# Eight-bit weights of a fused two-layer kernel: constants added and taken off, or a clipped weight times its ratio

## The chip, the cores and the metric

One Trainium2 chip; the program runs on 8 cores, each on its own four of the 32 sequences, with no exchange between them. The time is that of the slowest core in microseconds on the device. TensorE is called PE in the profile (PEld for its weight loads), VectorE DVE, ScalarE ACT, GpSimd POOL, SyncE SP.

## The reference

```python
x = x + xattn(layernorm(x), ctx, ctx, mask, w_q, w_k, w_v, w_o, b_o)   # 32 heads of 8, 8 groups, causal
x = x + bitnet_ffn(layernorm(x), w_gate, w_up, w_down, ln_weight)      # ternary weights, 8-bit activations
x = x + wkv(layernorm(x), ctx, w, u)                                   # a scan over 64 positions
x = x + fp8_ffn(layernorm(x), w_gating, w_linear)

def bit_linear(x, w):                  # activation_quant: 127 / max|x| per row; weight_quant: -1, 0, 1 by mean|w|
    return activation_quant(x) @ weight_quant(w).T
def bitnet_ffn(x, w_gate, w_up, w_down, ln_weight):
    h = silu(bit_linear(x, w_gate)) * bit_linear(x, w_up)
    return bit_linear(rms_norm(h, ln_weight), w_down)
def qdot(x, w):                        # both rounded to float8_e4m3fn
    return dot(x.astype(E4M3), w.astype(E4M3), preferred_element_type=bfloat16)
def fp8_ffn(x, w_gating, w_linear):
    return qdot(gelu(qdot(x, w_gating[0])) * qdot(x, w_gating[1]), w_linear)
```

x and ctx are (32, 64, 256) in float32; the hidden width is 1024. The change is about `w.astype(E4M3)`, the rounding of the three weights (gate, up and linear, 256 x 1024 each) of the last part.

## The kernel before

A core holds its 256 rows as two tiles of 128 rows (t = 0, 1). Each of the four parts has its letter in the names: a (attention), b (ternary feed-forward), c (scan), d (eight-bit feed-forward); w_ is work on weights. Each engine has a queue that is written out by hand: a list of calls such as `a_low(0, 2)` (tile 0, part 2), done in just that order. Between engines an instruction waits on counting semaphores (`E["w_mag"]`), and a waiting instruction holds up all that stand behind it in its queue. So the order of the calls is the schedule.

Loads: SyncE starts all large loads at the start, in the order x, queries' weights, context, constants, first eight-bit weight, the three ternary weights, the second and third eight-bit weight; each of the six is 1 MB, 128 x 2048 floats.

Attention: PE turns x, makes queries, keys and values, adds masks and scores (`a_scores`), VectorE takes maxima (`a_maxima`, L1041), PE makes the scores again by key (`a_scores_by_key`), ScalarE takes exponentials (`a_exp`, L845), VectorE splits off the low half (`a_low`, L1055), PE weighs the values. Ternary feed-forward: ScalarE sums |w| (`w_add_columns`), rounds (`w_round`, L860) and takes signs (`w_signs`, L864) in halves of 1024 columns; VectorE quantises (`b_integers`, `b_hidden_integers`, L1156), gates (`b_gated`, L1127) and adds the result to x (`b_sum`, L1160). A one-column GpSimd instruction takes each inverse root (`root`, `b_rms`). PE has products of zeros (`clock_...`) in its queue where it would be idle.

An eight-bit weight is rounded by adding a constant that depends on its power of two, and taking it off again. VectorE masks out the powers (`w_powers`, L1083: the upper 16 bits of each float, ANDed) and makes the constants (`w_constants`, L1087), in bfloat16, 2048 columns at a time. GpSimd adds (`w_put_on`, L315) and subtracts (`w_take_off`, L320) in pieces of 256 columns, eight per weight, into the bfloat16 weight `w8`. These 48 pieces are spread over the whole of GpSimd's queue, between the roots, the bias (`a_bias`), the rates of the scan (`rates`, L296 to L300) and its decays (`keeps`).

## Time and profile before

| | us |
|---|---|
| three runs: median (lowest to highest) | 90.3 (89.48 to 90.51) |
| the profiled execution: time | 88.95 |
| its span on the slowest core, first to last instruction | 87.4 |
| spans of the eight cores | 85.0 to 87.4 |
| busy: PE, DVE, POOL, ACT | 64.7, 68.6, 54.8, 48.7 |

The rows are of the slowest core of one execution. The 1.55 us between its time and its span lie outside the instructions. A row of a group gives how many instructions of a line and shape there are, their busy time and the mean of one; a row of the timeline merges neighbours of one kind (x5), with the idle time before them and what ended it in brackets.

### The profile page before, as it was taken

The page shows a single profiled execution, that of the slowest core. Times are in us where ns is not written, and L with a number is a line of the kernel's source. Part 1 is how long each engine was busy: PE and PEld are TensorE (multiplying, and loading weights), DVE is VectorE, ACT ScalarE, POOL GpSimd, SP SyncE. Part 2 cuts the span into 40 slices and gives each one's busy share as a digit, 9 for nine tenths or more (in the row PEclk, how much of TensorE's full clock was granted, in tenths as well). Part 3 has the DMA queues.
Part 4 walks back from the last instruction along what each step waited for, and adds up shares of the span by engine and source line. Part 5 has one row for each costly group of instructions (what it writes and reads, how often), then busy time and mean ns, then how long its engine had stood idle before and what let it go on. Part 6 is the DMA issues. An engine that isn't in the chain of part 4 may idle for free.

```text
span 87.4 us, 1618 instructions; the slowest of 8 cores (85.0 to 87.4 us)
## 1 busy us (share of the span) xinstructions
PE 64.7 (74%) x496; PEld 35.6 (41%) x496; DVE 68.6 (79%) x176; ACT 48.7 (56%) x88; POOL 54.8 (63%) x90
## 2 busy tenths in 40 slices
PE   1996698759699899986498949853394986829640
PEld 1333685325345676543142416332222315518330
DVE  0214334998979999999999989957899999999960
ACT  0623176679089999994998996086040019316110
POOL 6620100049999994999799999798440899690000
PEclk9999759995555555599999999999555579999999
DMA  0969999999999920000000000000000000000003
GB/s 0 176 183 287 312 319 341 334 326 310 338 302 356 356 90 0 0 0 0 0 11 0 0 0 0 0 0 0 0 0 0 0 4 8 0 0 0 0 16 104
DMA packets 2746, 9.12 MB, mean 104 GB/s; under 512 B 433, under 2 KB 1330, under 8 KB 1970
## 3 DMA queue, kind: packets, MB, share of 16 engines
q1 hardware_dynamic: 2304, 8.82, 32.6%
q10 hardware_dynamic: 434, 0.20, 0.8%
q8 instruction: 4, 0.07, 0.3%
q14 instruction: 4, 0.03, 0.1%
HBM read 8.75 MB, written 0.26 MB: 103 GB/s over the span
## 4 chain that ended last, share of the span: by engine, by line
DVE 34%; POOL 28%; PE 18%; DMA 6%; issue 6%; ACT 2%; SPq 1%; POOLq 1%; DVEq 0%; ACTq 0%
POOL raw L315 9%; POOL w L320 7%; DMA x_all<-in_x 6%; DVE late L1196 4%; POOL b_hw L325 3%; PE bank L548 3%; PE bank L455 2%; PE bank L553 2%; PE bank L567 2%; DVE w_const L1083 2%; PE bank L482 2%; POOL c_rs L287 2%; DVE soft L1055 2%; DVE soft L1211 2%; POOL bs L329 2%
## 5 line engine op out<-in xcount | busy, mean ns | idle before, releaser
L417 PE MATMUL bank<-zeros 128*128 128x512 bf16 x76 | 25.3, 473 | 2.2 <-POOL half L270 1.8
L315 POOL TENSOR_TENSOR raw<-raw,w_const 128x256 f32<-128x256 f32 x16 | 12.2, 772 | 1.2 <-DVE w_const L1087 1.2
L417 PEld LDWEIGHTS bank<-zeros 128*128 128x128 bf16 x76 | 8.2, 115 | 10.9 <-issue 7.8
L315 POOL TENSOR_TENSOR raw<-raw,q 128x256 f32<-128x256 f32 x8 | 5.1, 666 | 9.4 <-DVE q L1087 9.4
L320 POOL TENSOR_TENSOR w<-raw,w_const 128x256 bf16<-128x256 f32 x16 | 10.5, 671 | 0.1
L860 ACT ACTIVATE raw<-raw,winv 128x1024 f32<-128x1024 f32 x6 | 6.8, 1149 | 1.2 <-DVE winv L1076 1.2
L845 ACT ACTIVATE soft<-bank,pad_col 128x512 f32<-128x512 f32 x8 | 5.0, 682 | 2.8 <-PE bank L553 2.8
L853 ACT ACTIVATE tern<-raw 128x2048 bf16<-128x2048 f32 x3 | 5.7, 1916 | 1.4 <-DMA raw<-in_w_gate 0.8
L1055 DVE TENSOR_TENSOR soft<-soft 128x512 f16<-128x512 f32 x8 | 6.5, 845 | 0.0
L864 ACT ACTIVATE tern<-raw 128x1024 bf16<-128x1024 f32 x6 | 6.2, 1055 | 0.0
L320 POOL TENSOR_TENSOR w<-raw,q 128x256 bf16<-128x256 f32 x8 | 6.2, 789 | 0.0
L997 DVE BATCH_NORM_STATS2 a_st<-x_all 128x6 f32<-128x256 f32 x2 | 0.9, 427 | 6.6 <-DMA x_all<-in_x 6.6
L907 ACT ACTIVATE d_xT<-bank 128x256 fp8e4<-128x256 f32 x2 | 0.8, 384 | 8.3 <-PE bank L650 8.3
L667 PE MATMUL bank<-d_xT,w 128*128 128x128 fp8e4 x64 | 4.2, 219 | 1.4 <-POOL w L320 1.4
L337 POOL TENSOR_TENSOR late<-late,ctxT 128x256 f32<-128x256 f32 x2 | 2.1, 1048 | 4.8 <-DVE late L1189 4.8
L1041 DVE TENSOR_REDUCE nmx<-bank 128x8 f32<-128x512 f32 x8 | 4.9, 676 | 0.0
L614 PE MATMUL bank<-tern,b_qT 128*128 128x512 bf16 x16 | 3.8, 378 | 1.2 <-ACT b_qT L867 1.2
L667 PEld LDWEIGHTS bank<-d_xT,w 128*128 128x128 bf16 x64 | 3.8, 97 | 2.1 <-issue 1.9
L548 PE MATMUL bank<-cb 128*128 128x256 bf16 x16 | 4.1, 412 | 0.7 <-DVE cb L1047 0.7
L910 ACT ACTIVATE soft<-bank 128x256 bf16<-128x256 f32 x8 | 3.0, 382 | 2.5 <-PE bank L667 2.3
L518 PE MATMUL bank<-cb 128*128 128x512 bf16 x8 | 3.1, 424 | 1.4 <-DVE nmx L1041 0.9
L567 PEld LDWEIGHTS bank<-vbd,soft 128*128 128x128 bf16 (+1 forms) x96 | 3.4, 107 | 1.6 <-issue 1.4
(158 smaller groups left out, 161.7 us busy)
## 6 DMA issues: line engine op xcount, KB each, us to landing
raw<-in_w_gating SPq DMA_DIRECT2D x2, 1024.0 KB, 15.1
raw<-in_w_gate SPq DMA_DIRECT2D x1, 1024.0 KB, 12.7
raw<-in_w_up SPq DMA_DIRECT2D x1, 1024.0 KB, 14.5
raw<-in_w_down SPq DMA_DIRECT2D x1, 1024.0 KB, 17.8
raw<-in_w_linear SPq DMA_DIRECT2D x1, 1024.0 KB, 23.2
lnw<-in_ln_w SPq DMA_DIRECT2D x1, 512.0 KB, 23.7
tail<-in_w_tail SPq DMA_DIRECT2D x1, 418.0 KB, 19.2
cb<-in_consts_b SPq DMA_DIRECT2D x1, 384.0 KB, 6.6
```

The lines of the kernel that those rows point to most:

```text
L315: G.tensor_tensor(raw8[:, w, part], raw8[:, w, part], magic[w][:, part], ALU.add)._wait_ge(E["w_mag"], w + 1).then_inc(E["w_add"], 1)
L320: G.tensor_tensor(w8[:, w, part], raw8[:, w, part], magic[w][:, part], ALU.subtract)._wait_ge(E["w_add"], W_PARTS * w + h + 1).then_inc(E[ ...
L417: mm(bank[at][:], zeros[:, 0:P], zeros[:], start=True, stop=True)
L548: mm(score_bank(i)[:, gi * D:(gi + 1) * D], stat2[:, c + G4 * gi, :], mov2[:, t, :], start=(gi == 0), stop=False, skip_group_check=True)
L567: last = mm(bank[3 + t][:, j * 18:(j + 1) * 18], part[:, t, c, here], vbd[:, t, v, g, :, :].rearrange("p b d -> p (b d)"), start=(part is ...
L667: last = mm(bk[:, (2 * a + h) * P:(2 * a + h + 1) * P], wg8[:, a, i, (2 * j + h) * P:(2 * j + h + 1) * P], d_xT[:, t, i, :], start=(i == 0 ...
L845: A.activation(probs[:, t, c, :], score_bank(TILES * G4 + n)[:], ACT.Exp, bias=pad_col[:, t:t + 1], scale=SCALE)._wait_ge(E["a_st"], n + 1 ...
L853: A.activation(tern[:, w, :], raw[:, w, :], ACT.Abs, accum_out=asum[:, w:w + 1])._wait_ge(E[loaded], 16).then_inc(E["w_abs"], 1)
L860: A.activation(w_half(w_rnd, w, h), w_half(raw, w, h), ACT.Identity, bias=ROUND, scale=winv[:, w:w + 1])._wait_ge(E["w_inv"], w + 1).then_ ...
L864: A.activation(w_half(tern, w, h), w_half(w_rnd, w, h), ACT.Sign, bias=-ROUND)._wait_ge(E["w_rnd"], 2 * w + h + 1).then_inc(E["w_tern"], 1)
L1041: V.tensor_reduce(nmx[:, t, c * 8:(c + 1) * 8], score_bank(i)[:].rearrange("p (r m) -> p r m", m=S), X, ALU.max, negate=True)._wait_ge(E[" ...
L1055: V.tensor_tensor(p_low[:, t, c, :], probs[:, t, c, :], p_high[:, t, c, :], ALU.subtract)._wait_ge(E["a_exp"], t * G4 + c + 1).then_inc(E[ ...
```

## The change

Three weights are rounded to eight bits by writing them to an eight-bit float tile (`FP8`). For each weight there are two such tiles: `w_near` is the weight clipped to -128 to 128 and converted; `w_ratio` is |w| / 128, converted, and raised to at least 1. Their product, written in bfloat16, is the rounded weight.

- ScalarE makes the ratio (`w_beyond`), VectorE clips (`w_clip`) and raises the ratio (`w_at_least_one`), each in halves of 1024 columns.
- For the first two weights GpSimd multiplies, in pieces of 256 columns (`w_join`). For the third, VectorE raises and multiplies in one instruction per half (`w_join_half`).
- `w_powers`, `w_constants`, `w_put_on` and `w_take_off` go, with their tiles.
- PE's last product waits for the two instructions of VectorE (`w_8v`) in place of GpSimd's 24 pieces; `d_powers` no longer waits for converted weights.
- The queues of PE, ScalarE, VectorE and GpSimd are put in a new order; the loads are not.

```diff
-            def w_put_on(w, h):
+            def w_join(w, h):
                 part = slice(h * PIECE, (h + 1) * PIECE)
-                G.tensor_tensor(raw8[:, w, part], raw8[:, w, part], magic[w][:, part], ALU.add)._wait_ge(E["w_mag"], w + 1).then_inc(E["w_add"], 1)
-            def w_take_off(w, h):
-                G.tensor_tensor(w8[:, w, part], raw8[:, w, part], magic[w][:, part], ALU.subtract)._wait_ge(E["w_add"], W_PARTS * w + h + 1).then_inc(E["w_8"], 1)
+                pool.wait_ge(E["w_clip"], 2 * w + h // 4 + 1)
+                G.tensor_tensor(w8[:, w, part], w_near[:, w, part], w_ratio[:, w, part], ALU.mult)._wait_ge(E["w_top"], 2 * w + h // 4 + 1).then_inc(E["w_8"], 1)
...
+            def w_beyond(w, h):
+                part = slice(h * HC * D // 2, (h + 1) * HC * D // 2)
+                if h == 0:
+                    act.wait_ge(E[("ld_g8", "ld_u8", "ld_l8")[w]], 16)
+                A.activation(w_ratio[:, w, part], raw8[:, w, part], ACT.Abs, scale=1.0 / E4_TOP, saturate=False).then_inc(E["w_far"], 1)
...
-            def w_powers(w):
-            def w_constants(w):
+            def w_clip(w, h):
+                part = slice(h * HC * D // 2, (h + 1) * HC * D // 2)
+                if h == 0:
+                    dve.wait_ge(E[("ld_g8", "ld_u8", "ld_l8")[w]], 16)
+                V.tensor_scalar(w_near[:, w, part], raw8[:, w, part], -E4_TOP, E4_TOP, ALU.max, ALU.min, saturate=False).then_inc(E["w_clip"], 1)
+            def w_at_least_one(w, h):
+                V.tensor_scalar(w_ratio[:, w, part], w_ratio[:, w, part], 1.0, None, ALU.max, saturate=False)._wait_ge(E["w_far"], 2 * w + h + 1).then_inc(E["w_top"], 1)
+            def w_join_half(w, h):
+                dve.wait_ge(E["w_clip"], 2 * w + h + 1)
+                V.scalar_tensor_tensor(out=w8[:, w, part], in0=w_ratio[:, w, part], scalar=1.0, in1=w_near[:, w, part],
+                                       op0=ALU.max, op1=ALU.mult)._wait_ge(E["w_far"], 2 * w + h + 1).then_inc(E["w_8v"], 1)
...
             def d_down(t):
-                pe.wait_ge(E["w_8"], 3 * W_PARTS)
+                pe.wait_ge(E["w_8v"], 2)
...
             def d_powers(t, h):
-                dve.wait_ge(E["w_8"], 2 * W_PARTS)
```

The new orders, where the work on weights stands in them (only the neighbours are shown):

```
GpSimd   root(0,a) root(1,a) | join(0,0..3) a_bias(0) join(0,4) a_bias(1) join(0,5..7) join(1,0) root(0,b)
         join(1,1) join(1,2) rates root(1,b) join(1,3) b_weigh(0) join(1,4) b_weigh(1) b_rms(0) b_rms(1) b_down_scale(0)
         join(1,5) join(1,6) b_down_scale(1) root(0,c) keeps join(1,7) root(1,c) c_values_now(0,1) root(0,d) root(1,d)
ScalarE  ... a_take_queries_turned(0) beyond(0,0) a_take_keys_turned(1) beyond(0,1) w_add_columns(0) w_add_columns(1)
         a_exp(0,0..3) w_add_columns(2) a_exp(1,0) a_exp(1,1) w_round(0,0) beyond(1,0) a_exp(1,2) a_take_heads(0) a_exp(1,3)
         w_round(0,1) beyond(1,1) w_signs(0,0) w_signs(0,1) w_round(1,0) a_take_heads(1) w_round(1,1) w_signs(1,0)
         beyond(2,0) w_signs(1,1) w_round(2,0) b_take(0) b_silu(0,0) b_silu(0,1) b_take(1) w_signs(2,0) ...
         w_round(2,1) b_squares(1,1) w_signs(2,1) beyond(2,1) b_take_hidden(0,0) b_take_hidden(0,1) w_keep ...
VectorE  ... a_queries_low(1) clip(0,0) a_keys_low(1) a_take_queries_turned(1) a_values_low(1) a_maxima(0,0..3) top(0,0)
         a_maxima(1,0) a_spread_maxima(0) a_maxima(1,1..3) w_mean(0) a_low(0,0) a_spread_maxima(1) a_low(0,1..3) top(0,1)
         a_inverse_sums(0) a_low(1,0) a_normalise_heads(0) clip(0,1) a_low(1,1) ... b_centre(0) top(1,0) clip(1,0) clip(1,1)
         w_mean(2) b_largest_of_x(0) clip(2,0) b_scale(0) ... b_integers(0) b_centre(1) join_half(2,0) b_largest_of_x(1)
         b_scale(1) ... clip(2,1) b_integers(1) b_gated(0,0) top(1,1) b_gated(0,1) ... largest_scaled(1) join_half(2,1) b_sum(0)
PE       a_scores_by_key(0,0) a_scores_by_key(0,1) a_turn_maxima(1) a_weigh_values(0,0) a_scores_by_key(1,0) ...
         (before: the turn of the maxima of tile 1 stood between the first two)
```

Here join, beyond, clip and top stand for `w_join`, `w_beyond`, `w_clip` and `w_at_least_one`. In the scan, `c_weight_sums(0)` moves ahead of `b_sum(1)`, the exponential of `w_keep` between the turned hidden values of the two tiles, and `c_enter` ahead of `c_take_now`; in the last part the first two `d_gated` move behind the second tile's sum.

## Rows read from the trace of the kernel before

**Rows 1.** Spans of all cores: the slowest, its span and mean granted TensorE clock.

```profile
core 4: 87.4 us, clock 0.824
```

**Rows 2.** Windows: length, busy us of PE, PEld, DVE, ACT, POOL (instructions); clock, DMA.

```profile
25.60:44.75 19.15, 16.67 (x169) 9.80 (x169) 18.56 (x52) 17.72 (x25) 17.28 (x23) 0.70 0.28 101
...
44.75:55.10 10.35, 8.73 (x51) 4.11 (x50) 9.49 (x25) 8.66 (x17) 10.14 (x16) 1.00 0.00 0
...
59.80:85.30 25.50, 16.20 (x112) 9.03 (x112) 23.72 (x58) 7.43 (x19) 12.43 (x18) 0.80 0.01 4
...
24.40:54.00 29.60, 25.50 (x212) 13.66 (x213) 27.98 (x74) 27.57 (x42) 27.52 (x38) 0.79 0.22 78
```

**Rows 3.** The chain that ended last, shares of the span by engine.

```profile
DVE 34%; POOL 28%; PE 18%; DMA 6%; issue 6%; ACT 2%; SPq 1%; POOLq 1%; DVEq 0%; ACTq 0%
```

**Rows 4.** Groups by line and form: count, busy us, mean ns, idle before.

```profile
L315 POOL TENSOR_TENSOR raw<-raw,w_const 128x256 f32<-128x256 f32 x16 | 12.2, 772 | 1.2 <-DVE w_const L1087 1.2
...
L320 POOL TENSOR_TENSOR w<-raw,w_const 128x256 bf16<-128x256 f32 x16 | 10.5, 671 | 0.1
...
L1055 DVE TENSOR_TENSOR soft<-soft 128x512 f16<-128x512 f32 x8 | 6.5, 845 | 0.0
...
L1083 DVE TENSOR_SCALAR w_const<-raw 128x2048 uint16<-128x2048 uint16 x2 | 3.2, 1577 | 0.0
...
L1225 DVE TENSOR_SCALAR soft<-soft 128x768 bf16<-128x768 bf16 x2 | 1.2, 584 | 0.0
```

**Rows 5.** The same view: forms nearest to the new instructions.

```profile
L864 ACT ACTIVATE tern<-raw 128x1024 bf16<-128x1024 f32 x6 | 6.2, 1055 | 0.0
...
L1156 DVE TENSOR_SCALAR b_hq<-b_hw,bs 128x512 int16<-128x512 f32 x4 | 1.8, 476 | 0.0
...
L1090 DVE TENSOR_SCALAR b_c<-x_all,b_mv 128x256 f32<-128x256 f32 x2 | 0.7, 345 | 0.0
...
L1189 DVE TENSOR_SCALAR late<-late 128x256 f32<-128x256 f32 x2 | 0.5, 272 | 0.0
```

**Rows 6.** Single lines of the code: duration in ns, min/median/max.

```profile
L1006 DVE TENSOR_SCALAR b_c<-x_all,c_mv,c_rs x2: 413/652/892, 57.5 to 62.1; 128x256 f32<-128x256 f32 x2
...
L1006 DVE TENSOR_SCALAR a_x<-x_all,d_mv,d_rs x2: 614/682/750, 70.5 to 76.6; 128x256 f32<-128x256 f32 x2
...
L1204 DVE TENSOR_TENSOR c_y<-late x2: 405/664/923, 66.7 to 73.0; 128x256 f32<-128x256 f32 x2
...
L1055 DVE TENSOR_TENSOR soft<-soft x8: 627/680/1206, 25.6 to 34.2; 128x512 f16<-128x512 f32 x8
...
L1225 DVE TENSOR_SCALAR soft<-soft x4: 216/282/821, 77.2 to 82.6; 128x768 bf16<-128x768 bf16 x2, 128x256 bf16<-128x256 bf16 x2
...
L315 POOL TENSOR_TENSOR raw<-raw,w_const x16: 661/666/1647, 34.4 to 77.0; 128x256 f32<-128x256 f32 x16
```

**Rows 7.** Timeline of ScalarE: start us, length, instruction, idle before.

```profile
24.41 1.26 ACT L845 ACTIVATE soft<-bank,pad_col 128x512 f32<-128x512 f32 x2 [2.78 <-PE bank L553]
```

**Rows 8.** Timeline of VectorE.

```profile
14.35 0.48 DVE L1027 SCALAR_TENSOR_TENSOR q<-bank,a_rs,q 128x256 bf16<-128x256 f32 x1 [1.50 <-ACT q L831]
...
16.53 1.23 DVE L1083 TENSOR_SCALAR q<-raw 128x2048 uint16<-128x2048 uint16 x1
17.80 0.69 DVE L1087 TENSOR_SCALAR q<-q 128x2048 bf16<-128x2048 bf16 x1
18.41 3.07 DVE L1041 TENSOR_REDUCE nmx<-bank 128x8 f32<-128x512 f32 x5
...
44.75 1.29 DVE L1127 TENSOR_TENSOR b_h<-bank,soft 128x512 f32<-128x512 f32 x2
...
55.06 0.48 DVE L1160 SCALAR_TENSOR_TENSOR x_all<-bank,bs,x_all 128x256 f32<-128x256 f32 x1
```

**Rows 9.** Timeline of GpSimd: the first and the last row of the rates.

```profile
27.24 0.66 POOL L296 TENSOR_SCALAR wless<-tail 128x2 f32<-128x2 f32 x1
...
29.05 1.82 POOL L300 TENSOR_SCALAR grow<-tail,wmore 128x64 f32<-128x64 f32 x2
```

More of the change, by code:

```diff
@@ L727, in _ @@
             clock_heads(0)
+            a_turn_heads(1)
+            clock_up(0)
+            w_add_rows(2)
+            a_output(1)
             clock_heads(1)
             clock_up(1)
-            w_add_rows(2)
-            a_turn_heads(1)
+            clock_up(2)
+            b_turn(0)
+            clock_up(3)
             clock_heads(2)
-            a_output(1)
-            b_turn(0)
             clock_heads(3)
@@ L1282, in _ @@
             mean_and_variance(0, "b")
[L1283 removed]
             a_normalise_heads(1)
             b_centre(0)
[L1286 removed]
+            w_at_least_one(1, 0)
+            w_clip(1, 0)
+            variance(0, "b")
+            w_clip(1, 1)
+            w_mean(2)
             b_largest_of_x(0)
+            w_clip(2, 0)
             b_scale(0)
+            b_scales(0)
             b_inverse_scale(0)
+            a_sum(1)
             b_factor(0)
[L1291 to L1294 removed]
             statistics(1, "b", "a_x1")
             mean_and_variance(1, "b")
+            b_integers(0)
+            b_centre(1)
             variance(1, "b")
[L1298 removed]
+            w_join_half(2, 0)
             b_largest_of_x(1)
```

267 lines of the change are left out of this document (115 added, 152 removed).

## The prediction

> **What bounds the kernel now.** I read the cores first: the page shows core 4, 87.4 us, at a mean granted clock of 0.824 [rows 1]. Then the windows, cut at the borders of the stages, because shares over the whole span hide where an engine is short [rows 2]. From 25.6 us on VectorE is the full engine: 18.56 of 19.15 us from the low parts up to the first gated product, 9.49 of 10.35 in the quantised feed-forward part, 23.72 of 25.50 in the two last stages. ScalarE is the second, and only in one stretch: from the first exponential to the turned hidden values of the first tile (24.4 to 54.0 us) it works 27.57 of 29.60 us. GpSimd looks full too (17.28 of 19.15, 10.14 of 10.35), but most of that is weight conversion, put as filler between the short instructions that others wait for. The chain of waits gives VectorE 34% and GpSimd 28% [rows 3]; what counts in the GpSimd share is short roots that queue behind filler pieces. So the change has to be read as an exchange: it empties GpSimd and loads the two engines that are full.
>
> **What goes.** On GpSimd, 24 additions and 24 subtractions of 256 columns. Two thirds of them are 12.2 and 10.5 us [rows 4], so all are about 1.5 x 22.7 = 34 us. On VectorE, three power extractions (one of 1.23 us [rows 8], two of 1.58 on average [rows 4]) and three constants of 0.69 [rows 8]: 4.4 + 2.1 = 6.5 us. An instruction here starts some 0.07 us before the one ahead of it ends (17.80 + 0.69 = 18.49, and the next starts at 18.41 [rows 8]), so 6.1 us leave the queue. The wait of the last stage's powers for the converted weights goes too; it had been met long before, and is worth nothing.
>
> **What comes.** GpSimd: 16 products of 256 columns. No row shows an eight-bit input there; the nearest have 0.67 us whether a 16-bit result or a float one is written [rows 4, 6], which makes 10.7 us, 23 us less work. From below, half of that would change nothing, as GpSimd is idle then anyway; from above I take twice, 1.3 us, for the range.
>
> ScalarE: six pieces of 1024 columns, float in and eight bits out. The sign pieces have the same shape and take 1.055 us [rows 5], 0.95 from start to start. The first two stand ahead of the first column sum, where ScalarE waits for weights; I cost them at nothing there, and without that cover they are 1.9 us ahead of the first exponential. The other four lie in the full stretch: 3.8 us.
>
> VectorE: six clips of 1024 columns (float to eight bits), four maxima of 1024 (eight bits to eight bits), two fused maximum-and-products of 1024. No row shows an eight-bit VectorE instruction. The nearest are 256 columns float to float at 0.272 us and 512 columns float to 16-bit at 0.476, with a scalar per partition [rows 5]: some 0.13 us for 256 columns more once 0.07 is taken off for the scalar (0.345 against 0.272 us for 256 columns with and without one), so 0.27 + 3 x 0.13 = 0.67 us for 1024, 0.60 from start to start. Bounds: 2048 columns of 16 bits take 0.69 [rows 8], so 1024 at least 0.35; the two-source quotient takes 0.405 for 256 at its best [rows 6], one column per cycle, which is 0.41 + 0.80 = 1.2 for 1024. I take 0.60 for clips and maxima, since float to 16 bits is nearest in kind, and 1.15 for the fused ones with their two sources. Sum: 10 x 0.60 + 2 x 1.15 = 8.3 us, net +2.2 us on the full engine. The Trainium skill (DVE: opcode table, instruction layouts, handler registers and perf-mode slots, section Perf-mode slots) lets a one-source instruction with an eight-bit or 32-bit stream reach two elements a cycle and not four; no row shows it for eight bits, and by it 0.35 falls away and the sum stays.
>
> **What the emptier GpSimd gives back.** The same VectorE instruction takes very different times here: 0.413 to 0.892 for one normalisation, 0.614 to 0.750 for the next, 0.405 to 0.923 for the quotient, 0.627 to 1.206 for the low parts, and one constant of 768 columns 0.821 [rows 6] where two have 1.17 together [rows 4], so 0.35 for the other. The long ones lie beside GpSimd filler, and filler stretches in turn, 0.661 to 1.647 [rows 6]. In the last two stages no filler is left: 0.48 + 0.54 + 0.52 + 0.47 = 2.0 us come back. In the attention stage GpSimd will stand blocked on its next inputs during most of the eight low parts (mean 0.845 [rows 4], least 0.627): about 1.5 us.
>
> Against this stands that filler and VectorE, as the rows show, don't run beside each other freely [rows 6], and twelve new VectorE instructions come. The Trainium skill (SBUF — State Buffer, section Who interferes with whom) has the rule: a VectorE instruction in a two-port mode, or with two inputs in SBUF, and a GpSimd one exclude each other, and the second waits out the first. By it each of the twelve could lose a piece of 0.67, 8 us in all; the trace agrees as to the kind, but there the undisturbed durations are about as frequent as the stretched ones.
>
> **Stage by stage**, in the profiled execution's times.
>
> Scores. Between the turned queries and the first maximum VectorE does the first product's powers and constants, 16.53 to 18.41. Now a clip stands earlier, where VectorE waited 1.50 us for ScalarE [rows 8], and one maximum of 0.6 stands between: 1.88 - 0.6 = 1.3 gained. The clip's wait for its weight is met: the powers at 16.53 read it without waiting. TensorE's second turn of the maxima now stands behind the first tile's scores by key, so I take 1.1. First exponential: 24.41 [rows 7] to 23.3.
>
> Middle. ScalarE: 27.57 + 3.8 = 31.4 us of work in a stretch of 29.6; with no idle left it ends at 23.3 + 31.4 = 54.7, and one wait for the second tile's turned inputs adds 0.3: 55.0 for 54.0. VectorE over 25.6 to 55.1 works 28.05 of 29.5 [rows 2]: it loses 4.2 (two powers, two constants), gains eight one-source and two fused pieces, 4.8 + 2.3, gets 1.5 + 0.5 back from freer neighbours and loses some 0.5 in new conflicts: +1.4, begun 1.1 earlier, so +0.3. ScalarE decides, at +1.0: the first gated product at 45.7 for 44.75, the first feed-forward sum at 56.1 for 55.06 [rows 8].
>
> GpSimd's new waits. The fifth product waits until about 30 for its maximum and clip; behind it stands the second bias, wanted near 40. The ninth waits until about 37; behind it stands the first tile's root, wanted near 39. The rates (27.24 to 30.87 [rows 9], 3.6 us) move between the two tiles' roots, so the second comes near 44, just when VectorE has run through its other work. VectorE's fused pieces wait for ScalarE's, with the second tile's chain behind them; by the sums above the inputs are there.
>
> Last stages. No weight work is left on any engine. Of the 2.0 us of relief plus 0.3 in smaller instructions, 0.4 goes for sums now queued ahead of the second feed-forward sum: 1.9. The exponential's table load moves off its use, at no gain, since ScalarE waits there.
>
> Sum: +1.0 - 1.9 = -0.9, less 0.2 for conflicts I can't place: **-0.7 us**. The profiled execution took 88.95 us (span 87.4 and 1.55 around it), so 88.25; the median of the runs is 90.3, 1.015 times the profiled one, and the prediction 90.3 x 88.25 / 88.95 = **89.6 us**. About 1% is what a measurement can tell from no change here.
>
> **Rivals.** *One column per cycle:* eight-bit pieces take 1.13 from start to start and not 0.60. Ten pieces cost 5.3 us more; the first two lie in slack, 4.2 remain, and VectorE's idle time in the middle swallows 1. It decides from about 0.75 per piece, when ScalarE no longer sets the middle: +3.2 on the forecast, 91.45 profiled, **92.8 us**. For it: no eight-bit row. Against it: narrowing to 16 bits costs nothing extra.
>
> *Conflicts:* if six new pieces in the middle wait 0.35 each for a product, VectorE is 2.0 later there, of which ScalarE's lateness hides 0.5: +1.5, 89.75 profiled, **91.1 us**. Products of 1.3 us, and so a late root of the second tile, give about the same.
>
> *The middle for nothing:* if ScalarE's four pieces fit into waits that the trace counts as work, or the low parts gain more, the first feed-forward sum comes no later than now: -1.9, 87.05 profiled, **88.4 us**. Against it: 27.57 of 29.60.
>
> **Chances.** Forecast 0.37 (its own range 88.7 to 90.6), middle for nothing 0.31, conflicts 0.15, one column per cycle 0.17. Faster by over 1% (under 89.4): nearly all of the third rival and a third of the forecast, 0.42. Slower by over 1% (above 91.2): the first rival, half of the second, little else, 0.26. Within 1%: 0.32. The range runs from 0.8 us under the best case, as that has an error of its own, to the worst: 87.6 to 92.8.
>
> **What would show it.** Clips and maxima at 0.67 us, fused pieces at 1.2, GpSimd's products at 0.67; the first exponential near 23.3; ScalarE without idle time to the first turned hidden values near 54.5; low parts near 0.65; in the last stages normalisations and quotients of 0.41 throughout, and 1.9 us less from the first feed-forward sum to the end. Wrong would be a clip of 1.2, a root in the middle that VectorE waits for by more than half a microsecond, or a first gated product before 45.

## The result and the profile after

The changed kernel is slower. Four runs: 91.25 us median (90.51 to 91.94), beside 90.41 (89.48 to 91.0) for the kernel before; the ratio is 1.019, interval 1.010 to 1.028. The forecast was 89.6, so the sign is wrong. The profiled execution took 91.94 us, and its slowest core is core 6. Ratios here and below leave out disturbed runs, which the medians contain and to which the profiled executions of both kernels belong, so a ratio can be a few tenths of a per cent off that of two medians.

The slowest core [rows 1], after:

```profile
core 6: 90.4 us, clock 0.830
```

First the prices, because everything else was built on them. One row per line of the code and tile, core 6 after: count, then minimum, median and maximum in ns.

```profile
L1062 DVE TENSOR_SCALAR w_near<-raw x6: 679/682/684, 16.7 to 45.2; 128x1024 fp8e4<-128x1024 f32 x6
L1067 DVE TENSOR_SCALAR w_ratio<-w_ratio x4: 684/689/693, 21.5 to 46.6; 128x1024 fp8e4<-128x1024 fp8e4 x4
L1073 DVE SCALAR_TENSOR_TENSOR w<-w_ratio,w_near x2: 1219/1221/1223, 42.4 to 55.4; 128x1024 bf16<-128x1024 fp8e4 x2
L836 ACT ACTIVATE w_ratio<-raw x6: 1051/1076/1102, 17.8 to 53.3; 128x1024 fp8e4<-128x1024 f32 x6
L317 POOL TENSOR_TENSOR w<-w_near,w_ratio x16: 636/642/1094, 22.3 to 61.0; 128x256 bf16<-128x256 fp8e4 x16
L984 DVE TENSOR_SCALAR b_c<-x_all,c_mv,c_rs x2: 414/414/415, 59.7 to 65.7; 128x256 f32<-128x256 f32 x2
L984 DVE TENSOR_SCALAR a_x<-x_all,d_mv,d_rs x2: 406/410/413, 73.7 to 79.7; 128x256 f32<-128x256 f32 x2
L1191 DVE TENSOR_TENSOR c_y<-late x2: 424/424/425, 69.7 to 76.1; 128x256 f32<-128x256 f32 x2
```

All five new prices are those of the forecast (0.67, 0.67, 1.2, 1.06, 0.67 us), and so are the freer neighbours: normalisations and quotients of the last stages take 0.41 and 0.42 throughout, where they took up to 0.89 and 0.92 [rows 6]. For GpSimd's products that is the median; some were stretched to 1.09, and the 16 take 12.1 us together where 10.7 was forecast. GpSimd's load still fell nearly as said, from 54.8 to 32.6 us. So neither a rate nor the relief of single instructions is at fault. What is at fault shows in the stretches. Windows of core 6 after (columns as in [rows 2]): from the first low part to the first feed-forward sum, from there to the end, and from the first exponential to the turned hidden values of the first tile:

```profile
25.33:57.60 32.27, 28.25 (x215) 15.56 (x213) 28.95 (x80) 31.51 (x46) 18.64 (x26) 0.74 0.20 67
57.60:88.32 30.72, 18.96 (x128) 11.95 (x130) 25.62 (x69) 8.83 (x21) 7.70 (x12) 0.83 0.01 3
24.56:55.48 30.92, 27.45 (x215) 15.15 (x215) 28.49 (x81) 30.79 (x45) 16.76 (x23) 0.72 0.23 78
```

The first two of these stretches in the kernel before (core 4; not among the rows ahead of the prediction):

```profile
25.62:55.06 29.44, 25.34 (x215) 13.86 (x216) 27.99 (x74) 26.36 (x41) 27.36 (x38) 0.81 0.18 66
55.06:85.30 30.24, 19.56 (x136) 10.83 (x134) 26.97 (x66) 10.11 (x22) 16.59 (x25) 0.83 0.01 3
```

The third number of busy time is VectorE's. In the first stretch it works 0.96 us more and stands idle 1.87 more (32.27 - 28.95 against 29.44 - 27.99). In the second it works 1.35 us less, as hoped, and stands idle 1.83 more. These are two single cores; the medians over all eight say the same of the waits and less of the work: the first stretch grew from 29.9 to 32.4 us and VectorE's work in it only from 28.4 to 28.9. VectorE's waits there from 30 us on, up to the one that ends the stretch, core 6 after:

```profile
32.62 1.07 DVE L1033 TENSOR_TENSOR soft<-soft 128x512 f16<-128x512 f32 x1 [0.67 <-ACT soft L810]
35.01 0.42 DVE L1049 TENSOR_TENSOR x_all<-x_all,bank 128x256 f32<-128x256 f32 x1 [0.28 <-PE bank L548]
44.45 0.21 DVE L1084 TENSOR_SCALAR bs<-bs,b_rs 128x1 f32<-128x1 f32 x1 [0.54 <-POOL b_rs L288]
```

TensorE's granted clock does not separate the cores there: from the first exponential to the first feed-forward sum four cores at 0.74 take 33.0 to 33.1 us, four at 0.80 to 0.85 take 33.2 to 33.7.

The last stages gave VectorE its time back, and VectorE spent most of it waiting. The row that starts them, whose wait still belongs to the stretch before, and the waits that follow, core 6 after:

```profile
57.60 0.48 DVE L1147 SCALAR_TENSOR_TENSOR x_all<-bank,bs,x_all 128x256 f32<-128x256 f32 x1 [0.93 <-POOL bs L331]
60.99 0.42 DVE L1153 TENSOR_TENSOR c_k<-bank,grow 128x256 f32<-128x256 f32 x1 [0.43 <-PE bank L601]
62.35 0.70 DVE L1161 TENSOR_TENSOR_SCAN late<-keep,c_in 128x260 f32<-128x260 f32 x1 [0.93 <-ACT c_in L864]
65.69 0.41 DVE L984 TENSOR_SCALAR b_c<-x_all,c_mv,c_rs 128x256 f32<-128x256 f32 x1 [0.40 <-POOL c_rs L288]
73.74 0.41 DVE L984 TENSOR_SCALAR a_x<-x_all,d_mv,d_rs 128x256 f32<-128x256 f32 x1 [0.38 <-POOL d_rs L288]
77.27 0.42 DVE L1195 TENSOR_TENSOR x_all<-x_all,bank 128x256 f32<-128x256 f32 x1 [0.72 <-PE bank L608]
79.39 0.42 DVE L1198 TENSOR_TENSOR soft<-bank,soft 128x256 bf16<-128x256 f32 x1 [0.32 <-ACT soft L882]
80.91 0.42 DVE L1198 TENSOR_TENSOR soft<-bank,soft 128x256 bf16<-128x256 f32 x1 [0.51 <-ACT soft L882]
```

A last one of 0.76 us, ahead of `d_sum`, is the same in both kernels. On core 4 of the kernel before the last three shown did not exist: no `c_sum` and no `d_gated` waited. Over all cores, `c_sum(1)` waited 0.13 to 0.41 us on five before and 0.53 to 0.78 on all eight after; a `d_gated` waited on two before and on all eight after. TensorE and ScalarE had mostly finished their part while VectorE was still busy with stretched instructions.

One profiled core is not eight, and loads land at different times on each, so from here on the stages are compared by their median over the eight cores of the profiled run. "First exponential" is the start of `a_exp(0, 0)`, in us from the start of the core; "middle" runs from it to the first feed-forward sum (`b_sum(0)`); "last" from there to the end of `d_sum(1)`. Each ratio is to runs of the kernel before on the same chip; times in us from different rows are not all of one chip. (The expectations quote some of these parts as sums of medians of smaller parts, up to 0.4 us off.)

| run | ratio to before (interval) | first exp. | middle | last |
|---|---|---|---|---|
| before | 1 | 22.0 | 31.2 | 30.6 |
| after | 1.019 (1.010 to 1.028) | 22.7 | 33.1 | 30.3 |
| old order in the last stages | 1.023 (1.005 to 1.042) | 23.0 | 33.6 | 30.3 |
| ScalarE's four pieces left out | 1.009 (1.003 to 1.015) | 22.2 | 33.1 | 30.1 |
| old order everywhere | 1.068 (1.054 to 1.082) | 22.6 | 35.6 | 29.6 |
| ScalarE's, VectorE's, GpSimd's pieces late | 1.009 (1.003 to 1.015) | 22.5 | 30.6 | 31.8 |
| VectorE's and GpSimd's pieces late | 1.013 (1.004 to 1.022) | 22.2 | 31.5 | 31.8 |
| one scale ahead of a root | 1.009 (1.004 to 1.013) | 22.8 | 32.1 | 31.0 |
| GpSimd's pieces late | 1.030 (1.016 to 1.043) | 22.8 | 33.2 | 31.0 |
| old order in the front | 1.016 (1.009 to 1.022) | 23.0 | 33.4 | 30.1 |
| pieces in VectorE's waits, first version | 0.997 (0.991 to 1.003) | 21.9 | 31.4 | 30.8 |
| the same, one mean moved | 1.002 (0.996 to 1.007) | 22.6 | 31.6 | 31.0 |
| the same, early calls as after | 0.986 (0.978 to 0.994) | 22.4 | 30.7 | 30.8 |

### The profile page after: what moved, and what is told of

The parts are those of the page before. It is cut to its first block, busy times and chain, and to the rows that moved or that the text cites. A ratio compares the mean times of both kernels' runs of the same rounds, so it can differ in the third digit from the quotient of the medians.

```text
span 90.4 us, 1613 instructions; the slowest of 8 cores (87.0 to 90.4 us)
## 1 busy us (share of the span) xinstructions
PE 64.8 (72%) x492; PEld 37.8 (42%) x496; DVE 66.9 (74%) x182; ACT 53.8 (59%) x94; POOL 32.6 (36%) x58
## 3 DMA queue, kind: packets, MB, share of 16 engines
q1 hardware_dynamic: 2304, 8.82, 30.2%
## 4 chain that ended last, share of the span: by engine, by line
DVE 40%; PE 23%; issue 13%; DMA 9%; POOL 8%; SPq 2%; ACT 2%; DVEq 0%; POOLq 0%
DMA wkv<-in_w_kv 9%; DVE nmx L1019 5%; DVE late L1183 4%; PE bank L632 3%; PE bank L382 2%; PE bank L532 2%; PE bank L548 2%; DVE w_ratio L1067 2%; DVE soft L1033 2%; PE bank L596 2%; DVE soft L1198 2%; PE bank L447 2%; POOL bs L326 2%; PE bank L420 2%; DVE b_h L1114 2%
## 5 line engine op out<-in xcount | busy, mean ns | idle before, releaser
L382 PE MATMUL bank<-zeros 128*128 128x512 bf16 x72 | 23.6, 455 | 3.1 <-POOL half L271 1.8
L317 POOL TENSOR_TENSOR w<-w_near,w_ratio 128x256 bf16<-128x256 fp8e4 x16 | 12.1, 775 | 18.6 <-DVE w_ratio L1067 11.2
L836 ACT ACTIVATE w_ratio<-raw 128x1024 fp8e4<-128x1024 f32 x6 | 6.5, 1078 | 0.0
L632 PE MATMUL bank<-d_xT,w 128*128 128x128 fp8e4 x64 | 5.3, 250 | 1.0 <-ACT d_xT L879 1.0
L632 PEld LDWEIGHTS bank<-d_xT,w 128*128 128x128 bf16 x64 | 4.9, 116 | 2.2 <-issue 2.2
L855 ACT CAST b_hqT<-bank 128x512 bf16<-128x512 int16 x4 | 2.3, 583 | 3.8 <-PE bank L585 3.8
L608 PE MATMUL bank<-cf,c_y 128*128 128x128 f32 x4 | 1.3, 433 | 4.3 <-DVE c_y L1191 4.3
L781 ACT CAST vbd<-bank 64x64 bf16<-64x64 f32 x4 | 0.9, 220 | 5.9 <-PE bank L420 5.8
L548 PE MATMUL bank<-tail,att 128*128 128x256 f32 x8 | 4.2, 674 | 0.2 <-ACT att L814 0.2
L1062 DVE TENSOR_SCALAR w_near<-raw 128x1024 fp8e4<-128x1024 f32 x6 | 4.1, 682 | 0.0
```

What stands on the lines that cost most here:

```text
L317: G.tensor_tensor(w8[:, w, part], w_near[:, w, part], w_ratio[:, w, part], ALU.mult)._wait_ge(E["w_top"], 2 * w + h // 4 + 1).then_inc(E[" ...
L382: mm(bank[at][:], zeros[:, 0:P], zeros[:], start=True, stop=True)
L548: last = mm(bank[3 + t][:, 0:D], att[:, t, e, :, :].rearrange("p b n -> p (b n)"), woT[:, e, :], start=(e == 0), stop=(e == 1))
L632: last = mm(bk[:, (2 * a + h) * P:(2 * a + h + 1) * P], wg8[:, a, i, (2 * j + h) * P:(2 * j + h + 1) * P], d_xT[:, t, i, :], start=(i == 0 ...
L836: A.activation(w_ratio[:, w, part], raw8[:, w, part], ACT.Abs, scale=1.0 / E4_TOP, saturate=False).then_inc(E["w_far"], 1)
```

## The experiments

All start from the changed kernel unless it is said otherwise; a moved call is shown once as - and once as +.

**Is the relief of the last stages lost to the new order?** VectorE from `b_sum(0)` on, TensorE from `b_down(0)` on and ScalarE from `c_enter` on run in the old order; of the moves:

```diff
 VectorE  b_largest_scaled(1)
-         b_sum(0) b_hidden_scale(1) ...
+         b_hidden_scale(1) b_hidden_inverse(1) b_hidden_factor(1) b_sum(0) ...
 VectorE  c_quotient(1)
-         c_sum(1) statistics(1, "d") ... d_gated(0, 0)
+         d_gated(0, 0) d_gated(0, 1) c_sum(1) ...
```

> The changed kernel with one thing undone: from b_hidden_scale(1) and b_sum(0) to the end, VectorE, TensorE and ScalarE run their calls in the order of the kernel before. Measured as the median over the eight cores, the way from the first feed-forward sum (b_sum(0)) to the last sum of the final stage is 30.6 us in the kernel before and 30.4 in the changed one, where the prediction had 28.7. Theory 1, the relief of VectorE and GpSimd in the last stages is real and the new order gives it back as waits for TensorE and ScalarE: with the old order that way falls to 28.5 to 29.3 and the kernel to 89.6 to 90.3. Theory 2, the relief is not worth anything because the path there runs over other engines anyway: the way stays at 30.1 to 30.7, the kernel at 91 to 91.5. Theory 3, the new order is the better one there and hides a loss: the way rises over 31, the kernel over 91.8.

The median of the last part stays at 30.3, the kernel at 91.68 us: theory 2, by the medians. The single cores say more. On cores 1 and 4 the last part falls to 29.26 us, which is theory 1's range; on the six others it takes 29.8 to 31.2. They differ by TensorE. Its eight products ahead of the second feed-forward sum took 1.04 us on cores 1 and 4, at a granted clock of 1.00, and 1.40 to 1.92 on the others, at 0.50 to 0.69; VectorE waits for them 0.38 us on core 1 and 1.15 on core 0. The 32 products that feed the second tile's gelu took 1.95 us on core 1 and 3.30 on core 0, in windows whose granted clock is 1.00 and 0.55, at the upper and near the lower of the two levels (2.4 and 1.2 GHz). On core 1 VectorE works only 24.93 us of the part's 29.26, and its new idle time stands also where the other order put it, ahead of products that wait for ScalarE's gelu (0.45 and 0.56 us). Once VectorE waits there, TensorE's clock reaches the end.

So with the full clock in both places the relief is worth 1.0 to 1.5 us (29.26 against 30.2 to 30.7 on the six cores of the kernel before that had it), and on no core 1.9. In the kernel before the eight products had the full clock on every core; in the changed kernel they had 0.50 to 0.69 on every core. Core 6 after, with TensorE's idle time ahead of the second tile's turn, and core 4 before:

```profile
59.71 0.61 PE L585 MATMUL bank<-cb,b_hq 128*128 128x128 bf16 x4 [2.62 <-DVE b_hq L1143]
61.10 1.99 PE L596 MATMUL bank<-tern,b_hqT 128*128 128x256 bf16 x8
```

```profile
56.66 0.85 PE L620 MATMUL bank<-cb,b_hq 128*128 128x128 bf16 x8 [0.34 <-DVE b_hq L1156]
58.71 1.04 PE L631 MATMUL bank<-tern,b_hqT 128*128 128x256 bf16 x8
```

Why the clock fell on some cores and not on others is not shown: core 1 of this run had 2.24 us of idle time there too and kept it.

**Does ScalarE set the middle?** Ratios of the second and third weight left out, so the output lacks the correction of weights beyond 128 there:

```diff
 ScalarE
-         w_beyond(1, 0) w_beyond(1, 1) w_beyond(2, 0) w_beyond(2, 1)
 GpSimd   root(1, "a")
+         no_ratio()          # one memset of w_ratio[:, 1:3, :]
```

> The changed kernel without the four ScalarE instructions that form the ratios of the second and third weight; the ratio tile is zeroed by one GpSimd instruction instead, so that the ratios become 1 (left out: the correction of weights beyond 128 in those two matrices). All orders are those of the changed kernel. From the first exponential to the first feed-forward sum the kernel before takes 31.0 us and the changed one 33.1 (medians over the cores). Theory 1, ScalarE's queue sets the middle: 4 x 1.08 us leave it, of which the loss of 2.1 comes back whole or more: 30.0 to 31.2, and the kernel at 88.6 to 89.6. Theory 2, the middle grew through the order or through VectorE's clips, maxima and fused products, which stay: 32.4 to 33.1, the kernel at 90.6 to 91.3.

The middle stays at 33.1: theory 2. ScalarE works 28.9 us there instead of 32.3 (medians), and that buys nothing in this stage. On core 6 the wait of 0.67 us for ScalarE ahead of a low part is gone, that for TensorE at the first attention sum has grown from 0.28 to 0.80, and the two for GpSimd stand:

```profile
34.02 0.42 DVE L1049 TENSOR_TENSOR x_all<-x_all,bank 128x256 f32<-128x256 f32 x1 [0.80 <-PE bank L552]
43.54 0.21 DVE L1084 TENSOR_SCALAR bs<-bs,b_rs 128x1 f32<-128x1 f32 x1 [0.61 <-POOL b_rs L288]
56.67 0.48 DVE L1147 SCALAR_TENSOR_TENSOR x_all<-bank,bs,x_all 128x256 f32<-128x256 f32 x1 [0.93 <-POOL bs L334]
```

The kernel itself measured lower than the changed one (1.009 against 1.019, intervals that overlap); the profile puts nothing of that in the middle.

**Method or order?** All queues in the order of the kernel before, each new call in the place of the removed one:

```diff
 VectorE
-         a_normalise_heads(0) w_clip(0, 1) a_low(1, 1) ... w_clip(1, 0)
+         a_normalise_heads(0) w_at_least_one(0, 1) w_clip(0, 1) a_low(1, 2) w_clip(1, 0)
...
 GpSimd
-         w_join(1, 0) root(0, "b") w_join(1, 1) w_join(1, 2) rates() root(1, "b")
+         rates() ... root(0, "b") ... root(1, "b") keeps() ... w_join(1, 1) ... w_join(1, 2)
```

> The method of the changed kernel in the queue orders of the kernel before: the removed calls go, each new call stands where the removed one of its weight stood or behind the call that feeds it, and everything else keeps its old place. Theory 1, the order costs and the method does not: the front goes back (start of the first exponential 22.2 us after the start of the core instead of 22.7, medians), the middle stays at 33 because ScalarE carries the same work, the last stages take 28.7 instead of 30.4; the kernel at 89.0 to 89.8. Theory 2, the method needs the new order, since its ScalarE pieces stand in the way of the exponentials or of the hidden tiles wherever they are put among the old calls: over 34 in the middle, the kernel over 91.5. Theory 3, neither: within 0.5 of the changed kernel.

95.05 us, the middle 35.6: theory 2 in its numbers, though not by ScalarE, which works 31.06 of 36.01 us there on core 6. As in the change, five clips, three maxima and two fused products fall into the middle; but here several meet GpSimd's products or its bias (two clips, a maximum and a fused product on core 6). Durations of clips and fused products on core 6 (679 to 684 and 1219 to 1223 in the change):

```profile
L1062 DVE TENSOR_SCALAR w_near<-raw x6: 679/682/1126, 15.9 to 46.6; 128x1024 fp8e4<-128x1024 f32 x6
L1073 DVE SCALAR_TENSOR_TENSOR w<-w_ratio,w_near x2: 1218/1368/1518, 44.5 to 58.4; 128x1024 bf16<-128x1024 fp8e4 x2
```

Summed over core 6's middle, clips, maxima, fused products and low parts take 4.30 + 2.61 + 2.74 + 6.57 = 16.2 us, in the change 3.40 + 2.06 + 2.44 + 5.79 = 13.7. So the new orders keep the pieces out of each other's way and save 2.5 us. The last part does get shorter here, 29.6: 1.0 of the 1.9 us forecast. The eight products ahead of the second sum took 1.04 us on every core here, at a clock of 1.00.

**The same work, later.** Everything that the second and third weight need after their clips is moved behind the middle:

```diff
 ScalarE  w_keep()
+         w_beyond(1, 0) w_beyond(1, 1)
 ScalarE  c_take_now(0)
+         w_beyond(2, 0) w_beyond(2, 1)
 VectorE  behind c_key(0), c_value_sums(0), c_quotient(1), d_gated(0, 3):
+         w_at_least_one(1, 0) | w_at_least_one(1, 1) | w_join_half(2, 0) | w_join_half(2, 1)
 GpSimd   behind keeps() and c_values_now(0):
+         w_join(1, 0..3) | w_join(1, 4..7)
```

> The changed kernel with the ratios of the second and third weight moved out of the middle: ScalarE forms them behind w_keep() and behind c_take_now(0), in the idle time of the last stages, and the maxima, fused products and GpSimd products that need them follow there. No work is left out. Theory 1, ScalarE's queue sets the middle and has room later: from the first exponential to the first feed-forward sum 30.6 to 31.5 instead of 33.1, the last stages 30.4 to 31.2, the kernel at 88.8 to 89.8. Theory 2, the middle is not set by ScalarE: 32.5 or more there and the kernel at 91 or above. Theory 3, the moved pieces stand in the way of the later ScalarE steps (c_enter, c_take, the roots' readers): the middle falls by 2, the last stages grow by 1.5 or more, the kernel within 0.5 of 91.

The middle falls by 2.5 to 30.6, and the last part grows by 1.5: theory 3 in its parts, with somewhat more left over, 90.35 us (a little below its range). Since three engines were relieved at once, two more runs take them apart. The first leaves ScalarE's queue as the change has it:

```diff
 ScalarE  (as in the change)
 VectorE  b_integers(0) b_centre(1)
-         w_join_half(2, 0) b_largest_of_x(1) ...
+         b_largest_of_x(1) ... c_quotient(1) w_join_half(2, 0)
...
```

> The changed kernel with VectorE's two maxima of the second weight and two fused products of the third moved into the last stages, and GpSimd's eight products of the second weight with them, as in the run that moved ScalarE's pieces too; ScalarE's four pieces stay where the change put them. Leaving ScalarE's four pieces out had moved the middle (first exponential to first feed-forward sum) from 33.1 only to 33.0, moving them together with VectorE's to 30.2. Theory 1, VectorE sets the middle and ScalarE has room: the middle falls to 30.2 to 30.8. Theory 2, the two engines are tied, ScalarE right behind VectorE (32.28 of 33.04 us busy): the middle falls only to 31.5 to 32.5. Theory 3, what helped was GpSimd's emptier queue: no telling from this run, see the next but one. The last stages grow to 31.5 to 32.

The second moves GpSimd's products only:

```diff
 GpSimd
-         w_join(1, 0) root(0, "b") w_join(1, 1) w_join(1, 2) ...
+         root(0, "b") ... keeps() w_join(1, 0) w_join(1, 1) w_join(1, 2) w_join(1, 3)
+         c_values_now(0) w_join(1, 4) w_join(1, 5) w_join(1, 6) w_join(1, 7)
```

> The changed kernel with GpSimd's eight products of the second weight alone moved into the last stages; VectorE's and ScalarE's queues are untouched. Theory 1, GpSimd's products in the middle are off the path: the middle stays at 32.7 to 33.2, the last stages stay or grow by up to 0.8 through shared SBUF use, the kernel at 91 to 91.8. Theory 2, they set the roots' times or stretch VectorE's work: the middle falls by 1 or more.

GpSimd's products alone: middle 33.2, no change, and the last part 0.7 longer. VectorE's with them: 31.5, at the edge of theory 2's range. All: 30.6. ScalarE's alone (above): 33.1. So VectorE's queue, its work and its waits together, sets the middle, and ScalarE stands right behind it. VectorE is not full there: it works 29.5 of 33.1 us in the changed kernel (medians), ScalarE 32.3. And of its four pieces, 3.8 us, only 1.6 come back, since ahead of the first feed-forward sum it then waits 1.1 us, on core 6 for TensorE's product. Windows from the first exponential to the first feed-forward sum, of core 6 with VectorE relieved, and of core 6 with both relieved:

```profile
21.91:53.37 31.46, 27.49 (x218) 15.28 (x211) 25.99 (x75) 31.37 (x47) 14.02 (x20) 0.73 0.28 95
```

```profile
23.17:53.14 29.97, 25.00 (x212) 14.09 (x211) 25.75 (x73) 27.93 (x43) 14.03 (x20) 0.78 0.26 93
```

With VectorE at 25.99 us the stretch is 31.46, and ScalarE (fourth number) has no pause in it; take its four pieces too, and it falls to 29.97.

**A scale behind a root.** The first feed-forward sum waits 0.93 us for a scale of one column. GpSimd's queue in the changed kernel, core 6; beside the first of these rows VectorE runs `w_join_half(2, 1)`, 55.44 to 56.66:

```profile
55.49 1.58 POOL L326 TENSOR_TENSOR bs<-bs,half 128x1 f32<-128x1 f32 x1 [3.57 <-DVE bs L1098]
57.15 0.19 POOL L327 TENSOR_TENSOR bs<-bs 128x1 f32<-128x1 f32 x1
57.29 0.19 POOL L331 TENSOR_TENSOR bs<-bs,wsq 128x1 f32<-128x1 f32 x1
```

The root of the second tile takes 1.58 us, that of the first 0.55 (so on every core), and the scale of the first tile, ready long before, stands behind it. One move:

```diff
 GpSimd   b_rms(0)
+         b_down_scale(0)
          b_rms(1)
-         b_down_scale(0)
```

> The changed kernel with one GpSimd call moved: b_down_scale(0) ahead of b_rms(1). In the changed kernel the first feed-forward sum waits 0.93 us for that scale, which is queued behind the second tile's root, and the root takes 1.58 us instead of 0.55 beside the fused product w_join_half(2, 1) on VectorE. Theory 1, the queue is the cause: the sum starts 0.6 to 0.95 earlier (the middle 32.2 to 32.5 instead of 33.1), and half of it or more reaches the end: 90.3 to 91.0. Theory 2, the sum then waits for TensorE's last product instead and nothing reaches the end: middle 32.9 to 33.1, the kernel unchanged.

On core 6 of this run the scale runs at 49.67 and the sum follows the fused product without a wait; the root still takes 1.58:

```profile
49.67 0.19 POOL L331 TENSOR_TENSOR bs<-bs,wsq 128x1 f32<-128x1 f32 x1 [0.22 <-DVE bs L1132]
53.02 1.58 POOL L326 TENSOR_TENSOR bs<-bs,half 128x1 f32<-128x1 f32 x1 [3.16 <-DVE bs L1098]
...
54.82 1.24 POOL L317 TENSOR_TENSOR w<-w_near,w_ratio 128x256 bf16<-128x256 fp8e4 x2
```

```profile
52.98 1.21 DVE L1073 SCALAR_TENSOR_TENSOR w<-w_ratio,w_near 128x1024 bf16<-128x1024 fp8e4 x1
54.11 0.48 DVE L1147 SCALAR_TENSOR_TENSOR x_all<-bank,bs,x_all 128x256 f32<-128x256 f32 x1
...
56.92 0.46 DVE L984 TENSOR_SCALAR b_c<-x_all,c_mv,c_rs 128x256 f32<-128x256 f32 x1 [0.59 <-POOL c_rs L288]
```

Theory 1: the middle is 1.0 shorter, the kernel at 90.36 us. So one call in the wrong place is over half of the middle's loss. The last part gives 0.7 of it back: the scan's first root now stands behind the stretched root and two products, 1.24 us together, on GpSimd, VectorE waits 0.59 for it, and the second tile's sum comes 5.9 us behind the first instead of 5.4.

**The front.** The orders of TensorE, ScalarE and VectorE up to the first exponential as before:

```diff
 TensorE
-         a_keys_values(0) a_turn_x(1) a_keys_values(1)
+         a_turn_x(1) a_keys_values(0) a_keys_values(1)
 ScalarE
-         a_take_x(1) ... a_take_queries(0)
+         a_take_queries(0) a_take_x(1)
```

> The changed kernel with the order of TensorE, ScalarE and VectorE of the kernel before from the start up to the first maxima and exponentials; everything behind is the changed kernel's. The prediction had the first exponential 1.1 us earlier, read on the slowest core; over eight cores it starts at 22.2 us before and 22.7 after (medians). Theory 1, it is set by the landing of the second feed-forward weight and the ScalarE sum over it that stands ahead (in the profile before, seven cores of eight start the exponential within 0.1 us of the end of that sum): the first exponential stays at 22.0 to 22.8, the kernel within 0.4 of the changed one. Theory 2, the new order of the front holds the queries back and costs what the removed powers gave: the first exponential at 21.0 to 21.6, the kernel at 90.3 to 90.7.

First exponential 23.0, 0.2 above theory 1's range, and 91.37 us, within it; theory 2 is out. What sets the exponential is seen on a core of the kernel before that is not the slowest. ScalarE, core 0 before:

```profile
19.83 1.91 ACT L853 ACTIVATE tern<-raw 128x2048 bf16<-128x2048 f32 x1 [0.49 <-DMA raw<-in_w_up]
21.64 0.19 ACT L853 ACTIVATION_READ_ACCUMULATOR tern<-raw 128x1 f32 x1
21.73 1.25 ACT L845 ACTIVATE soft<-bank,pad_col 128x512 f32<-128x512 f32 x2
```

The sum over the second ternary weight waits for its load, and the exponential stands right behind it. This is so on seven of the eight cores before. The prediction read the eighth, core 4, where ScalarE waited 2.78 us for TensorE [rows 7]. In this run, with the old order in front, the exponential on core 0 is as late as there:

```profile
19.91 1.91 ACT L818 ACTIVATE tern<-raw 128x2048 bf16<-128x2048 f32 x1 [1.29 <-DMA raw<-in_w_up]
21.73 0.19 ACT L818 ACTIVATION_READ_ACCUMULATOR tern<-raw 128x1 f32 x1
21.82 1.83 ACT L810 ACTIVATE soft<-bank,pad_col 128x512 f32<-128x512 f32 x3
```

On core 6 after, the slowest, another load came first: TensorE's first keys and values waited 1.96 us for the context's weights, and they now stand ahead of the second tile's turned x. ScalarE reached its two ratio pieces late, and the two sums follow them without a pause, almost up to the exponential:

```profile
11.26 0.68 PE L420 MATMUL bank<-wkv,ctxT 128*128 128x128 f32 x4 [1.96 <-DMA wkv<-in_w_kv]
...
19.48 1.06 ACT L836 ACTIVATE w_ratio<-raw 128x1024 fp8e4<-128x1024 f32 x1
20.44 1.90 ACT L818 ACTIVATE tern<-raw 128x2048 bf16<-128x2048 f32 x1
22.33 1.90 ACT L818 ACTIVATE tern<-raw 128x2048 bf16<-128x2048 f32 x1
```

On cores 2 and 5 after, too, the sums wait for no load. On these three cores the first two ratio pieces, which the prediction put at nothing, stand in the exponential's way.

**A version that uses the waits.** VectorE's pieces stand where it waited in these runs, ScalarE's ratios where ScalarE waits, the scale ahead of the root:

```diff
 VectorE
+         w_clip(1, 0) a_sum(0)  |  w_clip(2, 1) b_scale(1)  |  w_join_half(2, 0) b_sum(0)
+         w_at_least_one(1, 0) c_key(0) w_at_least_one(1, 1)  |  c_quotient(1) w_join_half(2, 1)
 VectorE  a_maxima(1, 3)
+         w_at_least_one(0, 0)
 ScalarE
+         w_beyond(2, 0) b_take_hidden(0, 0)  |  w_keep() w_beyond(1, 0) w_beyond(1, 1)  |  c_take_now(0) w_beyond(2, 1)
 GpSimd   w_join(1, ...) behind keeps() and c_values_now(0), b_down_scale(0) ahead of b_rms(1)
```

> A version from what the runs so far point to: the method of the change, no work left out. VectorE's new pieces stand where VectorE waited in the runs: a clip of the second weight ahead of the first attention sum (0.8 us of wait), a clip of the third ahead of b_scale(1) (0.36), one fused product ahead of the first feed-forward sum (1.16), the maxima of the second weight around c_key(0) (0.43 and 0.94), the other fused product ahead of c_sum(1) (0.78). ScalarE's pieces of the second weight follow w_keep(), one of the third stands ahead of b_take_hidden(0, 0), one behind c_take_now(0). GpSimd's products of the second weight follow, and b_down_scale(0) stands ahead of b_rms(1). If VectorE's load sets the middle and these waits are free, the middle takes 29.0 to 30.0 (30.2 with the simpler move), the last stages 30.8 to 31.4 (31.8), the kernel 88.8 to 89.6, faster than the kernel before by about 1%. If other waits take the place of these: middle 30.2 or more, the kernel at 90 to 90.6, no faster than before.

90.06 us, ratio 0.997: the second outcome. The last part is as expected (30.8, with one fused product in it), the middle is not (31.4). Two more versions follow. The first moves one call, `w_mean(2)`, ahead of which core 2 waited 0.93 us for TensorE:

```diff
 VectorE
-         w_mean(2) b_largest_of_x(0)
+         b_inverse_scale(0) w_mean(2)
```

> The version with VectorE's pieces in its waits (90.06 us, ratio 0.997), with one more call moved: w_mean(2) from ahead of b_largest_of_x(0) to behind b_inverse_scale(0). In that version's profile core 2 waits 0.93 us there for TensorE's sum of the third weight, which on that core runs at the lower of the two clock levels, and core 4 waits 0.16; the cores take 29.9 to 32.2 us for the middle. If that wait is what spreads the cores: the middle 30.0 to 31.0 on every core, the kernel 89.0 to 89.8, faster than before by about 1%. If the other waits of those cores (0.76 for the first gate's ScalarE result) follow from the lower clock and not from this wait: 89.8 to 90.2, no difference.

Middle 31.6, 89.71 us, ratio 1.002: no difference, so that wait was not what held the middle. What the two versions have in common is 11.4 us from the first exponential to the first attention sum, where the late version has 10.4. The second puts the two early calls back where the changed kernel has them:

```diff
 against the first of the two:
-VectorE  w_clip(1, 0) a_sum(0)                  a_maxima(1, 3) w_at_least_one(0, 0)
+VectorE  w_clip(1, 0) variance(0, "b")          a_maxima(0, 3) w_at_least_one(0, 0)
```

> The better half of each version so far: the first maximum of the first weight and the first clip of the second stand where the changed kernel has them (with the pieces only moved late, the way from the first exponential to the first attention sum took 10.4 us; with these two calls moved it took 11.4), everything behind is as in the version with VectorE's pieces in its waits (last stages 30.8 against 31.8). If the two halves add up: middle 30.4 to 30.9, last stages 30.7 to 31.0, the kernel about 0.9 us below that version, 88.8 to 89.4, faster than before by about 1%. If the middle is held by another engine once VectorE's pieces are gone from it (TensorE at its lower clock, ScalarE): 31.2 or more, the kernel at 89.7 to 90.2, no difference from before.

89.27 us median of 12 runs beside 90.14; ratio 0.986, interval 0.978 to 0.994: faster than the kernel before, and by its interval than the changed one. Middle 30.7, last part 30.8, as the first theory had them. Core 4 in the middle and in the last part:

```profile
22.78:53.79 31.01, 27.19 (x216) 15.32 (x215) 27.32 (x77) 28.84 (x44) 14.02 (x19) 0.72 0.27 94
53.79:84.60 30.81, 18.70 (x132) 11.09 (x132) 28.55 (x72) 12.47 (x26) 13.13 (x19) 0.83 0.01 4
```

In the last part VectorE works 28.55 of 30.81 us, 2.9 more than in the changed kernel (25.62 of 30.72), at the same length. That is the use of the relief: it was room for work more than time. Where the 1.4% arises the table shows only in part: the middle is 0.5 shorter, the other two columns 0.2 to 0.4 longer. In the middle TensorE's clock now tells the cores apart: three cores at 0.81 to 0.83 take 29.9 to 30.3 us, four at 0.71 to 0.73 take 30.8 to 31.8.

## Why the prediction was wrong

**What comes, what goes.** The prices of single instructions were right. The one-column-per-cycle rival fell with the first clip, 0.68 us. The trace agrees with the rule of the Trainium skill (DVE: opcode table, instruction layouts, handler registers and perf-mode slots, section Perf-mode slots) that was set beside the estimate. Of the 1.5 us that the low parts were to give back, 1.1 came (6.9 to 5.8 us, medians over the cores).

**Scores, first exponential 23.3.** Failed. The term of 1.1 us was read on core 4, and it was VectorE's 1.9 us of powers and constants. They did go, but on seven cores the load of the second ternary weight and the sum over it had set the exponential; the median is 22.7 after 22.0. The first two ratio pieces, put at nothing, lie ahead of these sums and are covered by waits for loads on five cores only. What of the 0.7 is the order and what the landing of loads in one execution, the runs don't settle: with the old order it was 23.0.

**Middle, ScalarE decides at +1.0.** The size from the first exponential on was near (forecast 56.1 - 23.3 = 32.8 against 55.06 - 24.41 = 30.65, so +2.15; measured 33.1 against 31.2, +1.9), but the engine was wrong, so the agreement is luck. ScalarE's own sum was good: forecast to have the turned hidden values 31.7 us after the first exponential, it did so after 30.9 (core 6), without a pause. Alone it gives a middle of 31.5, as the run with VectorE's pieces late shows. VectorE's balance was put at +1.4 less the 1.1 of an earlier start. Its work grew by 0.96 (0.5 over all cores), less than that; its waits grew by 1.87, for which the balance had nothing. Of these, the 0.93 for a scale behind a stretched root is shown to cost the middle 1.0. The rest are waits for ScalarE, TensorE and a root (0.67, 0.28 and 0.54 on core 6); that two engines which feed each other overlap less well than two separate sums assume is the likely reading, argued and not shown.

**GpSimd's new waits.** The products that wait for their maxima harmed nobody in the middle, as said (33.2 with them moved). The sign of being wrong that the prediction named did come, a root that VectorE waits for by more than half a microsecond (0.54). The larger harm came from a side that was not priced: VectorE's fused product beside a one-column root, 0.55 to 1.58 us, and a scale queued behind it. The Trainium skill (SBUF — State Buffer, section Who interferes with whom) says that only the port pair which VectorE and GpSimd share causes contention and that it is an exclusive lock; by that the root waits for the whole product. The trace agrees: the root starts 0.05 us behind the product's start and ends 0.4 behind its end. The prediction used the rule for pieces of 0.67 us against each other and not for 1.2 us against a root.

**Last stages, -1.9.** Failed, and it is the largest miss: measured -0.3. The durations came back as forecast, 1.35 us of VectorE's work net of the sums moved in. The step that failed is to call that time. The sentence "No weight work is left on any engine" was taken to mean that VectorE remains the bound there. (It is not quite so of the order either: three of GpSimd's products, 1.9 us, run from the first feed-forward sum on; no wait of VectorE on core 6 is put down to them.) But in 23.72 of 25.50 [rows 2] VectorE already waits 1.8 us for others, and the chain through TensorE and ScalarE (turn, gelu, products) was right behind. Cut at the second feed-forward sum, the medians are 4.7 and 25.9 us before, 5.4 and 25.0 after: 0.9 of the relief arrived behind that sum, and 0.6 was lost ahead of it, where 0.4 was forecast for the sums moved in. There TensorE's products ran at its lower clock, for which the sum had no term. How much of the 0.6 is the clock stays open: in the run with the old front, two cores with the full clock needed 5.07 us between the sums and four at 0.50 needed 5.45 to 5.53, but all of them ended the last part after 29.9 to 30.2.

**The sum.** Forecast -1.1 + 2.15 - 1.9 + 0.2 from front, middle, last stages and conflicts; measured +0.7 + 1.9 - 0.3, the conflicts within these. Of the rivals, *conflicts* (91.1 us) comes nearest in time, but not by its mechanism: the pieces that it named ran undisturbed in the new order (clips 679 to 684 ns) and were stretched only in the old one.

## What to carry to other kernels

In the last stages here the busiest engine was 93% full, and the next bound lay a few per cent below it: before time freed on such an engine is counted, find the engine that ends next, and count no more than the gap. Read a term on all cores, not on the slowest one alone, since there the wait that is typical may be missing. And where a change moves work between engines that are both full, look first for the places where each of them waits: the same instructions made this kernel 1.9% slower where the change put them and 1.4% faster (interval 0.6 to 2.2) where engines had been waiting.

## What the runs showed of the hardware

A GpSimd instruction on one column, 0.55 us by itself, took 1.58 beside a VectorE instruction of 1.22 us with two SBUF inputs. GpSimd's products took 0.64 us for 256 columns of eight-bit inputs, hardly less than the 0.67 of its additions of floats [rows 6]. A VectorE instruction with one source that writes eight bits took 0.68 to 0.69 us for 1024 columns whether it read floats or eight-bit numbers. TensorE's eight products ahead of the second feed-forward sum took 1.04 us at a granted clock of 1.00 and 1.92 at 0.50 (last stages in the old order).
